# Local attention: two of four groups take the row maximum as the bias of the exponential, with a new order of work on three engines

### What does this kernel compute?

```python
q = _rms_norm((x @ Wq.T).reshape(bsz, seqlen, H, HD).transpose(0, 2, 1, 3))      # H = 16, HD = 16
k = _rms_norm((x @ Wk.T).reshape(bsz, seqlen, KVH, HD).transpose(0, 2, 1, 3))    # KVH = 4
v = (x @ Wv.T).reshape(bsz, seqlen, KVH, HD).transpose(0, 2, 1, 3)
q = _apply_rotary(q, cos, sin) * q_gain.astype(q.dtype)[None, :, None, None]
k = _apply_rotary(k, cos, sin)
...
mask = (pos[:, None] >= pos[None, :]) & (pos[:, None] - pos[None, :] < WINDOW)   # WINDOW = 64
scores = jnp.einsum('bhqd,bhkd->bhqk', q, k_full) * scale
scores = jnp.where(mask[None, None], scores, jnp.finfo(scores.dtype).min)
att = jax.nn.softmax(scores, axis=-1)
y = jnp.einsum('bhqk,bhkd->bhqd', att, v_full)
y = jnp.einsum('bpitd,poi->bpotd', yp, pair_mix)                                 # yp: y in pairs of heads
out = y.transpose(0, 2, 1, 3).reshape(bsz, seqlen, dim) @ Wo.T
```

### What was edited?

Four things are done in the attention. Groups 2 and 3 no longer pass through `lower`: ScalarE takes their exponential in four instructions of 128 columns, each with its column of the negated maximum as bias (the last tile keeps `lower` for all groups). Two copies out of PSUM go from ScalarE to VectorE: that of the projection (`raw_out`, 128 x 384) and that of the transposed probabilities of group 0 (`probs_copy`, 128 x 512). The three engines list their work in another order. On PE, `masked` comes after the transposes of group 1, `transpose_outputs` before `lower(0)`, and the transposes of the next input before the output product. The maxima and exponentials go in the order 0, 1, 3, 2 and 0, 3, 1, 2. In the retention, the rotary sum of tiles 1, 3 and 5 goes from VectorE to GpSimd, where that of the others is.

```diff
...
-        def summed_at_once(n):
-            return isinstance(n, int) and n in (1, 3, 5)
         def transposed(b, j):
...
                     n = U * i + k - AHEAD
-                    if live(n, NT) and not summed_at_once(n):
+                    if live(n, NT):
                         rotary_sum(n, k)
...
                 last.then_inc(qk_read, 1)
-            def rotary_sum(n, at):
-                dve.wait_ge(qk_read, n + 1)
-                r = at % 2
-                nc.vector.tensor_tensor(qk[:, r, :, :, :], qk[:, r, :, :, :], qk_sin[:, r, :, :, :], ALU.add
-                                        ).then_inc(qk_done, 1)
...
                         dve.wait_ge(tables_loaded, 16 * (len(first["tables"]) - 2))
-                    if summed_at_once(n):
-                        rotary_sum(n, k - AHEAD)
-                        values(n, k)
                     if live(n - 1, NT):
                         masked(n - 1, k - 1)
-                    if live(n, NT) and not summed_at_once(n):
+                    if live(n, NT):
                         values(n, k)
...
         C0 = 1
+        TOPS = (0, 1, 3, 2)
         block = c.enter_context(nc.Block())
...
             return isinstance(n, int) and n == NT - 1
+        def subtracted(n):
+            return TOPS if final_tile(n) else TOPS[:2]
+        def exponentials(n):
+            return TOPS if final_tile(n) else (0, 3, 1, 2)
...
             dve.sem_inc(xt_ready, TB)
+            dve.sem_inc(raw_done, 2)
             for ready in (sq_sum_done, rot_done, rot_sum_done):
...
                                    ).then_inc(stats_done, 1)
+            def aggregate(n, k):
                 dve.wait_ge(stats_done, n + 1)
...
+            def raw_out(n, k):
+                dve.wait_ge(sq_done, n + 1)
+                at_least(dve, v_done, n - 1)
+                nc.vector.tensor_copy(raw[:, k % 2, :], pj[:, 0:QKV]).then_inc(raw_done, 1)
             def rotary_sum(n):
...
                     dve.wait_ge(sc_full, n + 1)
-                at_least(dve, lowered, WKV * (n - 1) + g + 1)
+                if g in TOPS[:2]:
+                    at_least(dve, lowered, 2 * (n - 1) + g + 1)
+                else:
+                    at_least(dve, exp_done, WKV * (n - 1) + exponentials(n - 1).index(g) + 1)
                 nc.vector.tensor_reduce(minus_top[:, g, :], sc[:, g, :].rearrange("p (c m) -> p c m", m=P),
...
                 dve.wait_ge(pt_full, WKV * n + g + 1)
-                dve.wait_ge(y_full, n)
+                at_least(dve, y_full, n)
                 nc.vector.tensor_copy(pt[:, g, :, :].rearrange("p c n -> p (c n)"), probs_bank(n, g)).then_inc(pt_done, 1)
...
                     n = U * i + k
+                    if fresh(n - 2):
+                        input_low(n - 2, k - 2)
                     if live(n - 6, NT) and not final_tile(n - 5):
                         divide(n - 6, k - 6)
-                    if fresh(n - 2):
-                        input_low(n - 2, k - 2)
                     if live(n - 3, NT) and not made(n - 3, 1):
...
                     if live(n - 4, NT):
-                        for g in range(WKV):
-                            row_max(n - 4, g)
+                        row_max(n - 4, 0)
+                        row_max(n - 4, 1)
+                        row_max(n - 4, 3)
+                    if fresh(n - 1):
+                        normalise(n - 1, i, k, 1)
                     if live(n - 6, NT):
                         output_low(n - 6)
+                    if live(n - 4, NT):
+                        row_max(n - 4, 2)
                     if live(n - 2, NT) and not made(n - 2, 1):
                         square_sums(n - 2)
-                    if fresh(n - 1):
-                        normalise(n - 1, i, k, 1)
+                    if live(n - 2, NT) and not made(n - 2, 3):
+                        raw_out(n - 2, k - 2)
+                    if early(n - 2):
+                        raw_out(2, 2)
+                    if fresh(n):
+                        statistics(n, i, k)
+                    if live(n - 4, NT) and not final_tile(n - 4):
+                        probs_copy(n - 4, 0)
                     if live(n - 2, NT) and not made(n - 2, 1):
                         rotate(n - 2, i, k, 2)
-                        rotary_sum(n - 2)
-                    if isinstance(n, int) and n == NT + 5:
-                        next_input_low(1)
+                    if fresh(n):
+                        aggregate(n, k)
                     if final_tile(n - 4):
...
                         residual(n - 6, i, k, 6)
-                    if fresh(n):
-                        statistics(n, i, k)
+                    if live(n - 2, NT) and not made(n - 2, 1):
+                        rotary_sum(n - 2)
+                    if isinstance(n, int) and n == NT + 5:
+                        next_input_low(1)
                     if isinstance(n, int) and n == NT:
...
-            def raw_out(n, k):
+            def squares(n):
                 act.wait_ge(qkv_full, n + 1)
...
                                      scale=WD ** -0.5).then_inc(sq_done, 1)
-                at_least(act, rot_done, n - 1)
-                at_least(act, v_done, n - 1)
-                nc.scalar.activation(raw[:, k % 2, :], pj[:, 0:QKV], ACT.Copy).then_inc(raw_done, 1)
             def probs_out(n, g):
-                act.wait_ge(pt_full, WKV * n + g + 1)
+                act.wait_ge(pt_full, WKV * n + (TOPS.index(g) if final_tile(n) else g) + 1)
                 at_least(act, y_full, n)
...
             def exponential(n, g):
-                act.wait_ge(lowered, WKV * n + g + 1)
                 at_least(act, pt_full, WKV * (n - 1) + g + 1)
+                if g not in subtracted(n):
+                    act.wait_ge(top_done, WKV * n + TOPS.index(g) + 1)
+                    for m in range(NC * PAIRS):
+                        last = nc.scalar.activation(pr[:, g, m, :], sc[:, g, m * P:(m + 1) * P], ACT.Exp,
+                                                    bias=minus_top[:, g, m:m + 1].bitcast(F32))
+                    last.then_inc(exp_done, 1)
+                    return
+                act.wait_ge(lowered, 2 * n + TOPS.index(g) + 1)
                 nc.scalar.activation(pr[:, g, :, :].rearrange("p c n -> p (c n)"), sc[:, g, :], ACT.Exp
...
                         probs_out(n - 5, 3)
-                    if live(n - 4, NT):
-                        exponential(n - 4, 0)
                     if live(n - 6, NT):
                         output_high(n - 6)
+                    first_, second, third, fourth = exponentials(n - 4)
+                    if live(n - 4, NT):
+                        exponential(n - 4, first_)
                     if live(n - 2, NT) and not made(n - 2, 3):
-                        raw_out(n - 2, k - 2)
+                        squares(n - 2)
                     if early(n - 2):
-                        raw_out(2, 2)
+                        squares(2)
                     if live(n - 4, NT):
-                        exponential(n - 4, 1)
-                        exponential(n - 4, 2)
+                        exponential(n - 4, second)
                     if live(n - 5, NT):
...
                     if live(n - 4, NT):
-                        exponential(n - 4, 3)
+                        exponential(n - 4, third)
+                        exponential(n - 4, fourth)
+                    if final_tile(n - 4):
                         probs_out(n - 4, 0)
-                    if final_tile(n - 4):
+                        probs_out(n - 4, 3)
                         probs_out(n - 4, 2)
-                        probs_out(n - 4, 3)
                     if isinstance(n, int) and n == NT + 4:
...
             act.sem_inc(xt_hi_done, TB)
-            act.sem_inc(raw_done, 2)
             act.sem_inc(sq_done, 2)
...
                 first = isinstance(n, int) and n < B
-                for g in range(WKV):
-                    rows_ = slice(WIN * (g % 2), WIN * (g % 2 + 1))
-                    at_least(pe, exp_done, WKV * (n - 1) + g + 1)
+                for half, g in enumerate((3, 1, 0, 2)):
+                    rows_ = slice(WIN * (half % 2), WIN * (half % 2 + 1))
+                    at_least(pe, exp_done, WKV * (n - 1) + exponentials(n - 1).index(g) + 1)
                     nc.tensor.matmul(sc[:, g, :], ident_b[rows_, :], masks[rows_, 0 if first else 1, :],
...
-                pe.wait_ge(top_done, WKV * n + g + 1)
+                pe.wait_ge(top_done, WKV * n + TOPS.index(g) + 1)
                 nc.tensor.matmul(sc[:, g, :], ident_r[:, :],
...
-                pe.wait_ge(exp_done, WKV * n + g + 1)
+                pe.wait_ge(exp_done, WKV * n + exponentials(n).index(g) + 1)
                 if not final_tile(n):
...
                         continue
-                    if here:
-                        masked(n - 4)
                     if past:
...
                     if here:
+                        masked(n - 4)
```

(19 more changed lines are left out.)

### What does the profiler show before the change?

One profiled execution on the slowest core, in us unless ns is written; L12 is line 12 of the kernel. 1 busy time (PEld: TensorE's weight loads), 2 busy tenths in 40 slices (PEclk: granted clock), 3 DMA queues, 4 the chain that ended last, 5 costly groups with the idle time before them and its releaser, 6 DMA issues. The chain is left out here.

```text
span 1483.2 us, 36342 instructions
## 1 busy us (share of the span) xinstructions
PE 1430.2 (96%) x13066; PEld 1182.4 (80%) x13066; DVE 1046.5 (71%) x2292; ACT 928.7 (63%) x1747; POOL 802.0 (54%) x878
## 2 busy tenths in 40 slices
PE   6999999999999999999999999998999999989998
PEld 5787878899886788888888988886777777768886
DVE  7877777564537887775755668775777877766775
ACT  4655565565544555555655567775777777768775
POOL 3566766411202576664734357776666666646674
PEclk9999999999999999999999999999999999999999
DMA  7000000100001000000300010000000000000101
GB/s 230 25 2 1 0 2 1 36 1 1 1 3 56 2 2 1 1 2 1 128 30 15 1 40 2 0 1 1 2 2 0 0 0 0 0 2 1 41 32 43
DMA packets 21175, 26.27 MB, mean 18 GB/s; under 512 B 1984, under 2 KB 19136, under 8 KB 20928
## 3 DMA queue, kind: packets, MB, share of 16 engines
q1 hardware_dynamic: 20768, 24.61, 5.0%
q10 hardware_dynamic: 288, 0.07, 0.0%
HBM read 20.48 MB, written 4.19 MB: 17 GB/s over the span
## 5 line engine op out<-in xcount | busy, mean ns | idle before, releaser
L548 DVE TENSOR_TENSOR ffn_h_lo<-ffn_h,ffn_h_hi 128x512 fp32r<-128x512 f32 x112 | 88.0, 786 | 120.5 <-ACT ffn_h_hi L759 120.5
L758 ACT ACTIVATE ffn_h<-ffn_hp,c_b 128x512 f32<-128x512 f32 x112 | 77.2, 689 | 145.5 <-PE ffn_hp L857 145.0
L548 DVE TENSOR_TENSOR ternary_ffn_h_lo<-ternary_ffn_h,ternary_ffn_h_hi 128x512 fp32r<-128x512 f32 x128 | 111.9, 875 | 74.8 <-ACT ternary_ffn_h_hi L759 74.5
L2223 POOL TENSOR_TENSOR win_rms<-win_sq_sum,win_minus_half 128x20 f32<-128x20 f32 x31 | 113.1, 3650 | 76.4 <-DVE win_sq_sum L2335 76.4
L870 PE MATMUL ternary_ffn_yp<-down_ternary,ternary_ffn_h_hi 128*128 128x256 f32 x512 | 132.1, 291 | 0.0
L1257 POOL TENSOR_TENSOR ret_qk<-ret_qk,ret_qk_sin 128x512 f32<-128x512 f32 x58 | 75.0, 1293 | 102.4 <-DVE ret_qk_sin L1364 102.0
L870 PE MATMUL ffn_yp<-down_hi,ffn_h_hi 128*128 128x256 f32 x448 | 127.4, 284 | 0.0
L870 PE MATMUL ternary_ffn_yp<-down_ternary,ternary_ffn_h_lo 128*128 128x256 f32 x512 | 127.4, 282 | 0.0
L1263 POOL TENSOR_TENSOR ret_rstd<-ret_sums,ret_minus_half 128x16 f32<-128x16 f32 x32 | 103.6, 3239 | 42.6 <-DVE ret_sums L1413 42.6
L870 PE MATMUL ffn_yp<-down_lo,ffn_h_hi 128*128 128x256 f32 x448 | 124.9, 279 | 0.0
L870 PE MATMUL ffn_yp<-down_hi,ffn_h_lo 128*128 128x256 f32 x448 | 124.9, 279 | 0.0
(11 more groups left out here) (330 smaller groups left out, 4680.3 us busy)
## 6 DMA issues: line engine op xcount, KB each, us to landing
staging<-in_w SPq DMA_DIRECT2D x4, 1024.0 KB, 6.2
ffn_x_in<-in_x SPq DMA_DIRECT2D x8, 512.0 KB, 3.8
X<-in_x SPq DMA_DIRECT2D x7, 512.0 KB, 8.0
out<-X SPq DMA_DIRECT2D x7, 512.0 KB, 2.9
staging<-in_wqkv SPq DMA_DIRECT2D x2, 768.0 KB, 4.8
rotary<-in_rotary SPq DMA_DIRECT2D x1, 1024.0 KB, 6.8
staging<-in_w_up SPq DMA_DIRECT2D x1, 1024.0 KB, 5.0
staging<-in_w_down SPq DMA_DIRECT2D x1, 1024.0 KB, 7.6
```

The lines of the kernel that those rows point to most:

```text
L548: nc.vector.tensor_tensor(h_lo[:, m % R, :], h[:, m % R, :], h_hi[:, m % R, :].bitcast(F32), ALU.subtract).then_inc(h_ready, 1)
L758: nc.scalar.activation(h[:, m % R, :], hp[m % 2][:, :], fn, bias=bias)
L2223: nc.gpsimd.tensor_tensor(rms[:, 1, :], sq_sum[:, :], minus_half[:, :], ALU.pow).then_inc(rms_work, 1)
```

### How long did it take before?

| | before |
|---|---|
| time, median of 3 | 1488.48 us (1485.63 to 1488.66) |
| profiled execution, its own time | 1484.94 us |
| profiled span | 1483.2 us |
| PE busy, share of the span | 1430.2 us, 96% |
| VectorE (DVE) | 1046.5 us, 71% |
| ScalarE (ACT) | 928.7 us, 63% |
| GpSimd (POOL) | 802.0 us, 54% |
| granted clock of PE, by stages of the attention | 1.00 |

### What was predicted before the run?

PE was taken to bound the kernel: about 0.5 us a tile saved by two products, 0.1 to 0.2 us lost waiting, so 0.37 us less; 31 tiles give 11.5 us. Predicted 1477 us, 8 times in 10 between 1471 and 1486.

### Faster or slower?

The edit saved 1.7% of the run time.

| | before | after |
|---|---|---|
| time, median | 1487.06 us (1484.68 to 1488.66, 4 runs) | 1460.79 us (1459.51 to 1462.58, 4 runs) |
| ratio to before | | 0.9825, 95% interval 0.9806 to 0.9845 |
| profiled span | 1483.2 us | 1457.6 us |
| PE, DVE, ACT, POOL busy | 1430.2, 1046.5, 928.7, 802.0 us | 1405.6, 1059.7, 927.1, 809.0 us |

What follows compares the result with a forecast made beforehand.

Steps and rivals of the forecast that it cites:

- PE sets the tile: Attention: PE bounds the kernel, busy for 79.03 of 80 us at clock 1.00, a tile taking 9.52 us.
- Two products less give about 0.5 us a tile: Attention: two of four lowering products leave PE, worth about 0.5 us together, leaving a tile at 9.0 us.
- VectorE's later release of the projection's bank: Attention: DVE frees the bank after maxima, normalisation and square sums; PE's output product waits 0.1 to 0.2 us a tile.
- The copies and short exponentials fit beneath PE's time: Attention: DVE takes two more copies, 0.5 and 0.6 us, so 8.6 us of ordered work in about 9.0.
- about even: Attention, ACT, 7.2 us a tile: gives away two copies, pays for eight short exponentials in place of two long ones.
- The short exponentials at 0.3 us each as the danger: Attention, way to slower: full 0.3 us each, no room on DVE, tile 9.7 us, kernel 1494 us; slower had chance 0.08.
- the ring: Attention: the cycle of maximum, exponential, mask and scores, setting the tile at 9.7 us instead of PE; slower had 0.08.
- The retention's three rotary sums change under 1 us: Retention: the change to the three rotary sums was forecast to matter by under 1 us.

### Why was the prediction wrong: one cause sized rightly, and half of the gain left out?

The change made the kernel 26.3 us faster (1487.06 to 1460.79 us, ratio 0.9825, interval 0.9806 to 0.9845). The forecast was faster, at 1477 us with a range of 1471 to 1486, so the direction was right and the size was not. The main cause is PE's time per tile in the local attention, which fell from 9.51 to 8.67 us: two of four products that add the maximum are gone (0.49 us), and the other 0.35 us come, nearly all, from the order of PE's work (0.31 us when it was changed alone): PE no longer waits for a copy out of the one transpose bank (0.19 us), and it does the same products in less time (about 0.12 us). Together this made the attention 22.6 us shorter. The rest comes mostly from the retention.

- **PE sets the tile.** Right. With all four products of the maximum put back into the new kernel, ScalarE had less work (53.69 us of 80 in place of 64.58) and the tile still grew from 8.67 to 9.16 us.
- **Two products less give about 0.5 us a tile.** Right. By that same run they are worth 0.49 us a tile, 15 us of the kernel by its ratio of 0.9926 against 0.9825, give or take 4.
- **The new order was given no term. This step failed.** PE's 79.03 busy us of 80 were read as work that only fewer products can shorten. Overlapping records hid a wait: in the kernel before, group 2's transposes started 0.85 us behind the first scores, 0.14 us after ScalarE had emptied the only bank that they can use; after, 0.66 us. The same 0.14 us from the end of the copy stands in the kernel with only the masks moved, ahead of group 1, and in the new kernel with the masks put back, ahead of group 2. PE's order around that bank alone, with every product and copy as before, brought the tile to 9.20 us and the kernel from 1484.96 to 1477.95 us. New order on all engines and moved copies together, with all products kept, gave 9.16 us; so PE's order carries nearly all of this part.
- **The order works as a pair.** With the masks alone moved between group 1 and group 2, the kernel took 1486.04 us beside 1485.67, no difference: the wait had moved ahead of group 1, since too little filled the time of group 0's copy. From the start of one group's transposes to that of the next, transposing, handing over and copying took 1.38 us in that kernel (1181.63 to 1183.01). The output product, moved between groups 0 and 1, fills that gap, and the masks the other. The output product moved alone was not run.
- **VectorE's later release of the projection's bank costs PE 0.1 to 0.2 us a tile. This step failed too: it charged about 5 us that were never paid.** In the trace after, that copy starts at 1181.98 and takes 0.55 us, so it ends at 1182.53; PE starts the output product at 1182.75, 0.14 us behind the start of the two transposes ahead of it, as close as in the other kernels with this order (1180.35 and 1180.48 in the one with PE's order alone). The transposes that the change put ahead of the output product cover the copy.
- **The copies and short exponentials fit beneath PE's time.** Right for the tile as it is, with VectorE at 74.34 of 80 us, or 8.1 of 8.67 us where 8.6 were forecast. It holds only with the copies moved, at least from behind the exponentials: with both put back on ScalarE, the kernel took 1507.67 us beside 1485.67, because the copy of group 0 stood behind the last short exponentials and PE waited up to 1.3 us for it in each tile (21.2 us in 16 tiles). The forecast called the exchange on ScalarE "about even". So it is in busy time (7.2 us a tile before, 7.0 after), but the busy time doesn't say who waits behind what.
- **The short exponentials at 0.3 us each as the danger.** Four of them in a row took 1.14 to 1.19 us, about 0.29 us each, so the feared cost is real, and the ring still did not set the tile. The Trainium skill, page "ScalarE: Activation LUTs", section "What ACT_TABLE_LOAD costs", gives about 280 ns plus 0.833 ns an element for an activation with a bias per partition, which by my estimate is 387 ns for 128 elements; the trace has 400 ns as the mean of one, in agreement.
- **The retention's three rotary sums change under 1 us. Mis-sized, and given no reason.** With that part alone the kernel went from 1484.96 to 1481.52 us, 3.4 us (ratio 0.9978, interval 0.9969 to 0.9987). In the old kernel VectorE made the sum and the values ahead of the masked scores of the same stretch, and PE waited for the masked scores 6 times over the two layers, 5.0 us; with the sums on GpSimd these waits are gone. The sum takes longer there (1.29 us in place of 0.69), and PE's waits for the sums grew from 3.8 to 6.8 us. That leaves 2.0 of the 3.4 us; where the rest comes from stays open.

The parts add up: 15 us for the two products, 7.0 us for PE's order, 3.4 us for the retention, 25.4 of 26.3 us. What is left is smaller than the uncertainty of the 15 us, and no run of its own shows it. The forecast's 11.5 us are about 16 us for the two products less 5 us for the wait that did not come, with nothing for the other two. The trace of the kernel with order and copies but all products has 301.7 us from the attention's first mask to the next part, against 309.9 before and 287.3 after, so 8.2 us for order and copies together and 14.4 us for the products, which fits. The order of VectorE's and ScalarE's work was not tried apart from the copies.

The part of the order's gain that is no wait for a copy was sized but not isolated. The output product, the masks and the transposes ahead of the first scores took 3.02 us in the kernel before and 2.87 us, in another order, in the kernel with PE's order alone. In the kernel before, PE's weight loads stand idle (called "issue") for 0.17 us where PE passes from the transposes to the masks on 64 rows, 0.42 us where it passes back, and 0.17 us where it passes to the scores on 32 rows. With the new order the masks follow transposes and the scores follow the masks: 0.17 and 0.42 us, one passage and 0.17 us less. The Trainium skill, page "TensorEngine Tiling (Array Packing)", section "Key Properties", says that changing the tiling mode drains TensorE. The trace agrees in that the idle time comes at these passages. That the saved passage is the cause is argued from this match; no run here shows it apart.

### What carries over to other kernels?

Where one buffer is filled by PE and emptied by another engine several times in a round, measure the time from one filling to the next and lay that much of PE's other work between them each time: here 1.4 us, and moving work from one gap to the other gained nothing until the first was filled again. A PE that reads as 99% busy can still wait, because matmul records overlap; compare the starts of successive groups, and weight loads that idle for "issue" just after another engine has ended. When an engine gets longer work, look at the copies that others wait for behind it: left in the queue behind the last exponentials, one cost about 1.3 us a tile where the engine's busy time still showed room, and on another engine it cost PE nothing. A place ahead of the long work was not tried here.

### What was not expected of the hardware?

- An idle stretch of PE's weight loads behind a finished copy was put down to "issue", 0.28 us before group 2's transposes, though it shrank to nothing when the copy ended sooner. With the masks alone moved, the profile named ScalarE's copy for 4 waits of 0.3 us in 17 tiles and called the others "issue"; it named ScalarE each time only where the wait was 1.3 us long.
- A biased exponential of 128 columns takes 400 ns, one of 512 columns without a bias pointer 620 ns; four short ones in a row take 1.14 us, close to two long ones in a row (1.09 us).
- VectorE copies 128 x 512 floats out of PSUM in 692 ns, ScalarE in 607 ns, so the copy got slower by its move, and the kernel was still faster than with the copies on ScalarE (1460.79 beside 1507.67 us).
